# The first expert's down-projection to rank 128: fp32 matmuls against three passes of split operands, in eight of sixteen slots

**Profile.** The page is one execution under the profiler, slowest core; times in us unless marked ns, Lnnn a source line. Parts: engine busy times, 40 slices in busy tenths (PEclk is TensorE's granted clock), DMA queues, the critical chain, the costliest instruction groups (busy, mean ns, idle before and its releaser), DMA issues. The chain is left out here.

```text
span 969.1 us, 17609 instructions
## 1 busy us (share of the span) xinstructions
PE 919.5 (95%) x5060; PEld 698.9 (72%) x5067; DVE 685.0 (71%) x2098; ACT 555.7 (57%) x1255; POOL 592.3 (61%) x565
## 2 busy tenths in 40 slices
PE   6999999999999999999999999889998999989996
PEld 3777777777777767777767776568994676658996
DVE  5657678888888797888898787474542567665553
ACT  4444655766757577674664443135663676635663
POOL 5678868868577586776867876544441244552443
PEclk8899999999999999999999999999999999999999
DMA  6890000000000000000000000435544000005552
GB/s 182 356 404 2 1 1 1 1 1 1 1 1 1 1 1 1 2 0 1 12 1 12 13 1 27 146 105 179 180 148 119 2 13 23 24 32 152 179 178 87
DMA packets 39774, 62.74 MB, mean 65 GB/s; under 512 B 7073, under 2 KB 23266, under 8 KB 37504
## 3 DMA queue, kind: packets, MB, share of 16 engines
q1 hardware_dynamic: 35136, 53.08, 16.7%
q0 software_dynamic: 4544, 8.54, 2.6%
HBM read 34.68 MB, written 27.82 MB: 64 GB/s over the span
## 5 line engine op out<-in xcount | busy, mean ns | idle before, releaser
L384 PE MATMUL bank<-split 128*128 128x512 f32 x544 | 244.0, 448 | 5.8 <-POOL split L1816 3.0
L386 PE MATMUL bank<-split 128*128 128x512 f32 x544 | 214.9, 395 | 0.0
L385 PE MATMUL bank<-split 128*128 128x512 f32 x544 | 213.8, 393 | 0.0
L909 ACT ACTIVATE sil<-bank 128x512 f32<-128x512 f32 x128 | 76.0, 594 | 147.2 <-PE bank L386 146.7
L384 PEld LDWEIGHTS bank<-split 128*128 128x128 f32 x544 | 103.0, 189 | 36.0 <-issue 10.4
L385 PEld LDWEIGHTS bank<-split 128*128 128x128 f32 x544 | 103.4, 190 | 26.3 <-issue 10.5
L1295 DVE TENSOR_TENSOR act<-bank,sil 128x512 f32<-128x512 f32 x128 | 87.7, 685 | 48.3 <-PE bank L386 25.4
L386 PEld LDWEIGHTS bank<-split 128*128 128x128 f32 x544 | 102.9, 189 | 23.8
L1772 POOL TENSOR_TENSOR act<-act 128x512 f32<-128x512 f32 x64 | 88.6, 1384 | 27.9 <-DVE act L1301 27.7
L1778 POOL TENSOR_TENSOR split<-act,split 128x512 fp32r<-128x512 f32 x64 | 89.7, 1403 | 16.5 <-ACT split L976 16.2
L735 PE MATMUL bank<-xlT,e 128*128 128x128 f32 x624 | 84.2, 278 | 7.8 <-ACT hT_e L1172 4.5
(11 more groups left out here) (314 smaller groups left out, 2010.7 us busy)
## 6 DMA issues: line engine op xcount, KB each, us to landing
e<-e_dram SPq DMA_DIRECT2D x78, 256.0 KB
rows_in<-yw SPq DMA_DIRECT2D x17, 1056.0 KB, 17.9
xin<-rows_in SPq DMA_DIRECT2D x78, 66.0 KB
e<-e_dram SPq DMA_DIRECT2D x4, 512.0 KB, 7.9
x<-rows_out SPq DMA_DIRECT2D x8, 256.0 KB, 4.6
rows_in<-yw,slot_i POOLq DMA_INDIRECT x64, 2.3
rows_out<-ob,ids POOLq DMA_INDIRECT x39
out<-ob,ids POOLq DMA_INDIRECT x39
```

The lines of the kernel that those rows point to most:

```text
L384: mm(dst, w[0], m[0], start=start, stop=False, **more)
L385: mm(dst, w[0], m[1], start=False, stop=False, **more)
L386: return mm(dst, w[1], m[0], start=False, stop=stop, **more)
L909: af(sil[(k - 1) % 2][:, :], bank[BH1[STEPS[k - 1][0] % 2]][:, :], ACT.Silu).then_inc(silu_done.sem, 1)
```

**Timings so far.**

| | before |
|---|---|
| median of three runs | 973.28 us (968.89 to 973.43) |
| profiled execution, its own time / span | 970.89 / 969.1 us |
| TensorE matmul busy | 919.5 us (95%) |
| VectorE busy | 685.0 us (71%) |
| ScalarE busy | 555.7 us (57%) |
| GpSimd busy | 592.3 us (61%) |
| `value` in fp32 (L444) | 58.8 us busy, 128 records, mean 592 ns |

**Computes.**

```python
base1 = t @ w1.T
base3 = t @ w3.T
h1 = base1[None] + SCALING * jnp.einsum('etr,efr->etf', jnp.einsum('td,erd->etr', t, a1), b1)
h3 = base3[None] + SCALING * jnp.einsum('etr,efr->etf', jnp.einsum('td,erd->etr', t, a3), b3)
act = jax.nn.silu(h1) * h3
out_e = jnp.einsum('etf,df->etd', act, w2) + SCALING * jnp.einsum('etr,edr->etd', jnp.einsum('etf,erf->etr', act, a2), b2)
out = jnp.einsum('te,etd->td', weights, out_e)
```

**Modification.** In the eight slots with the attention's middle block, the four fp32 products of `value` become `mm3` on split activations `firsts[j]` and the already split `a2s`. ScalarE makes four high parts more in such a slot, GpSimd two low parts (j = 0, 1) and VectorE two (j = 2, 3). The masked `ua`, `ud` get two buffers each, so their wait changes; buffers are laid out anew; some semaphores are merged to make room.

```diff
+            firsts = [(part(47 + j), part((5, 6, 51, 52)[j])) for j in range(J)]
...
# TensorE
+                    n = s.a_up
                     for j in js:
-                        pe.wait_ge(*act_done(g, STEP[j, 0]))
-                        last = mm(bank[BV][:, :], a2[:, j, :], act0[j][:, :], start=j == 0, stop=j == J - 1)
+                        if n is None:
+                            pe.wait_ge(*act_done(g, STEP[j, 0]))
+                            last = mm(bank[BV][:, :], a2[:, j, :], act0[j][:, :], start=j == 0, stop=j == J - 1)
+                        else:
+                            pe.wait_ge(*(first_low(n, j + 1) if j < 2 else last_low(n, j - 1)))
+                            last = mm3(bank[BV][:, :], tuple(w[:, rows(j)] for w in a2s), firsts[j], j == 0, j == J - 1)
...
# ScalarE
+                def first_high_of(j):
+                    if s.a_up is None:
+                        return
+                    act.wait_ge(*act_done(g, STEP[j, 0]))
+                    act.wait_ge(*v_ready(g - 1, 1))
+                    af(firsts[j][0], act0[j][:, :], ACT.Copy).then_inc(first_high.sem, 1)
...
                 a_high()
+                first_high_of(0)
+                first_high_of(1)
                 silu(3)
...
                 mask(1)
+                first_high_of(2)
                 silu(6)
...
                 a_mid(1)
+                first_high_of(3)
                 a_gate(1)
...
# VectorE
+                def first_low_of(j):
+                    if s.a_up is None:
+                        return
+                    dve.wait_ge(*first_high(s.a_up, j + 1))
+                    v.tensor_tensor(firsts[j][1], act0[j][:, :], firsts[j][0].bitcast(F32), ALU.subtract
+                                    ).then_inc(last_low.sem, 1)
...
-                    dve.wait_ge(*u_low(q - 1))
-                    v.tensor_tensor(ua[i][:, :], u_bank(q, i)[:, :], mT0[:, :], ALU.mult).then_inc(u_masked.sem, 1)
+                    dve.wait_ge(*h3_ready(q - 2))
+                    v.tensor_tensor(ua[p][i], u_bank(q, i)[:, :], mT0[:, :], ALU.mult).then_inc(u_masked.sem, 1)
...
                 a_leaky(0)
+                first_low_of(2)
                 masked(0)
+                first_low_of(3)
                 act(7)
                 masked(1)
...
# GpSimd
+                def first_low_of(j):
+                    if s.a_up is None:
+                        return
+                    pool.wait_ge(*first_high(s.a_up, j + 1))
+                    pool.tensor_tensor(out=firsts[j][1], in0=act0[j][:, :], in1=firsts[j][0].bitcast(F32), op=ALU.subtract
+                                       ).then_inc(first_low.sem, 1)
...
                 total(1)
+                first_low_of(0)
                 sums_low(g, 0)
                 mask_diff()
                 sums_low(g, 1)
                 f_scale()
                 a_scale()
                 r_scale(s.r_stat)
+                first_low_of(1)
                 up_low(q, 0, 0)
```

More of the change, by code:

```diff
@@ L112, in build @@
         wT = [sb(f"wT{i}", [P, S]) for i in range(2)]
-        ua, ud = [sb(f"ua{k}", [P, S]) for k in range(2)], [sb(f"ud{k}", [P, S]) for k in range(2)]
         sil = [sb(f"sil{i}", [P, S]) for i in range(2)]
-        act0 = [sb(f"act0{j}", [P, S]) for j in range(J)]
         r1 = sb("r1", [P, S]); r2 = sb("r2", [P, S]); oT = sb("oT", [P, S])
-        w1, w3, b1, b3 = act0
         w2 = oT
@@ L159, in build @@
         yn_l = [yn_f, yn_a]
-        zT, pr_, pT = mT1, act0[0:2], act0[2:4]
         vu = [z, h2]
         nb_l = sb("nb_l", [P, T]); nmx = sb("nmx", [P, 2]); rs = sb("rs", [P, 2]); rsi = sb("rsi", [P, T])
-        with nc.sbuf_tensor("split", [P, 43 * S], F32R) as split:
+        with nc.sbuf_tensor("split", [P, 53 * S], F32R) as split:
             def part(n):
@@ L169, in parts @@
                 return part(n), part(n + 1)
[L171 to L178, removed]
+            w1s, w3s, b1s, b3s = (parts(17 + 2 * i) for i in range(4))
+            a1s, a3s = (tuple(split[:, 25 * S + (k + i) * P:25 * S + (k + i + 1) * P] for k in range(2)) for i in (0, 2))
+            ts = [parts(26), parts(28)]
+            uas, uds = ([[(part(30 + 4 * p + 2 * k + i), part(9 + 4 * p + 2 * k + i)) for i in range(2)] for p in range(2)] for k in range(2))
+            gs = [(part(38 + j), part(j)) for j in range(J)]
+            w2s, a2s = parts(42), parts(44)
+            hTs = part(46), part(4)
+            firsts = [(part(47 + j), part((5, 6, 51, 52)[j])) for j in range(J)]
         act1 = [sb(f"act1{j}", [P, S]) for j in range(J)]
+        hT = sb("hT", [P, S])
+        act0 = [sb(f"act0{j}", [P, S]) for j in range(J)]
         act_ = [act0, act1]
-        hT = sb("hT", [P, S])
+        with nc.sbuf_tensor("masked_u", [P, 8 * S], F32) as masked_u:
+            ua, ud = ([[masked_u[:, (4 * p + 2 * k + i) * S:(4 * p + 2 * k + i + 1) * S] for i in range(2)] for p in range(2)] for k in range(2))
+        w1, w3, b1, b3 = act0
+        zT, pr_, pT = mT1, act0[0:2], act0[2:4]
         yT = [tT, hT]
@@ L222, in build @@
         routing_constants, rows_zeroed = sem("routing_constants", 8 + E), sem("rows_zeroed")
-        prod_ready, prod_saved, scaled, hT_low, weight_high, weight_low, weight_rest = (
-            sem("prod_ready"), sem("prod_saved"), sem("scaled"), sem("hT_low"), sem("weight_high"), sem("weight_low"), sem("weight_rest"))
-        bn_f, stat_f, rstd_f, normed_f, ynT_f = sem("bn_f", 4), sem("stat_f"), sem("rstd_f", 2), sem("normed_f"), sem("ynT_f")
+        prod_ready, late_made, scaled, hT_low, weight_high, weight_low, weight_rest = (
+            sem("prod_ready"), sem("late_made"), sem("scaled"), sem("hT_low"), sem("weight_high"), sem("weight_low"), sem("weight_rest"))
+        bn_x, stat_f, rstd_f, normed_f, ynT_f = sem("bn_x", 4), sem("stat_f"), sem("rstd_f", 2), sem("normed_f"), sem("ynT_f")
         t_ready, t_low, logits_ready, top2_steps = sem("t_ready"), sem("t_low"), sem("logits_ready"), sem("top2_steps", 9)
-        onehots, delta, tanh_done, slot_w = sem("onehots", 2), sem("delta"), sem("tanh_done"), sem("slot_w", 2)
+        onehots, delta, slot_w = sem("onehots", 2), sem("delta"), sem("slot_w", 3)
         maskT_ready, maskT_saved, mdiff_ready = sem("maskT_ready", 3), sem("maskT_saved", 3), sem("mdiff_ready")
@@ L231, in build @@
         h1_ready, h3_ready, silu_done, act_done = (sem(n, 8) for n in ("h1_ready", "h3_ready", "silu_done", "act_done"))
-        weighted = sem("weighted", 4)
+        weighted, first_high, first_low, last_low = sem("weighted", 4), sem("first_high", 4), sem("first_low", 2), sem("last_low", 2)
         summed, sum_high, sum_low, v_ready, r_done, r_ready = sem("summed", 4), sem("sum_high", 4), sem("sum_low", 4), sem("v_ready", 2), sem("r_done", 2), sem("r_ready")
@@ L257, in build @@
         wts_in = [sem(f"wts_in{i}", 16) for i in range(WT)]
-        e2_loaded, eb2_steps = sem("e2_loaded"), sem("eb2_steps", 6)
+        e2_loaded = sem("e2_loaded")
         tile_T, xlT_saved, hid_ready, relu_act, relu_dve, o_ready, ob_ready = (
@@ L264, in build @@
         fetched = [sem(f"fetched{i}", 16) for i in range(NCH)]
-        bn_l, stat_l, rstd_l, normed_l, ynT_l = (
-            sem("bn_l", 4), sem("stat_l"), sem("rstd_l", 2), sem("normed_l"), sem("ynT_l"))
+        stat_l, rstd_l, normed_l, ynT_l = sem("stat_l"), sem("rstd_l", 2), sem("normed_l"), sem("ynT_l")
         yT_saved, zT_ready, zT_saved, v1_ready, v1_saved = (
@@ L401, in products @@
                 tr(bank[3][:, 0:E * J], eb1r[:, :], ident[0:E * J, 0:E * J]).then_inc(prod_ready.sem, 1)
-                pe.wait_ge(prod_saved.sem, 1)
+                pe.wait_ge(late_made.sem, 1)
                 mm(bank[2][:, 0:P], wq_l1[:, :], wak[:, :], start=True, stop=True).then_inc(prod_ready.sem, 1)
-                pe.wait_ge(prod_saved.sem, 4)
+                pe.wait_ge(late_made.sem, 4)
             def first_layer(s):
@@ L865, in _ @@
             keep_busy(9)
-            pe.wait_ge(*eb2_steps(0))
+            pe.wait_ge(late_made.sem, 10)
             pe.wait_ge(e2_loaded.sem, 16 * len(e2_loads))
@@ L893, in products @@
                 act.wait_ge(prod_ready.sem, 2)
-                af(wak[:, :], bank[0][:, 0:P], ACT.Copy).then_inc(prod_saved.sem, 1)
-                af(wuT[:, :], bank[1][:, 0:P], ACT.Copy).then_inc(prod_saved.sem, 1)
+                af(wak[:, :], bank[0][:, 0:P], ACT.Copy).then_inc(late_made.sem, 1)
+                af(wuT[:, :], bank[1][:, 0:P], ACT.Copy).then_inc(late_made.sem, 1)
                 act.wait_ge(prod_ready.sem, 3)
-                af(eb1T[:, :, :].rearrange("p e j -> p (e j)"), bank[3][:, 0:E * J], ACT.Copy).then_inc(prod_saved.sem, 1)
+                af(eb1T[:, :, :].rearrange("p e j -> p (e j)"), bank[3][:, 0:E * J], ACT.Copy).then_inc(late_made.sem, 1)
                 act.wait_ge(prod_ready.sem, 4)
-                af(gmat[:, :], bank[2][:, 0:P], ACT.Copy).then_inc(prod_saved.sem, 1)
```

(37 more changed lines are left out.)

**Predicted.** TensorE was taken to bound the kernel: six slots at 0.65 us and two at 0.27 us give 4.4 us, less about 1 us contention, so 973.3 - 3.4 is 969.9 us. Predicted 970.0 us, range 966.5 to 974.5 us.

**After the run.** The kernel needs nearly the same time, 0.34% less.

The changed kernel takes 967.8 us (median of 22 runs, 963.64 to 971.54). The kernel before, run beside it, takes 970.71 us (22 runs, 967.86 to 973.47). The ratio is 0.9966, with a 95% interval of 0.9956 to 0.9977: faster by 0.34%, some 3.3 us (the two medians lie 2.9 us apart). The 973.28 us of the three first runs of the kernel before was at the upper end of what it does.

The account below looks back on a forecast made before the run.

Parts of the forecast that it names:

- The rate: TensorE's four value products per slot: 3.44 us in fp32, 2.76 us as three passes, so 0.68 us less per slot.
- The saving: Whole kernel: 4.4 us kept by the eight slots, less about 1 us for contention, 3.4 us in all.
- Where the rest goes: Of at most 5.4 us in eight slots, TensorE's shorter program keeps 4.4 us, less about 1 us for contention.
- six slots without sorting: Changed slots that have no sorting: each keeps 0.65 us, from VectorE's wait of 0.69 us for TensorE.
- two with sorting: Changed slots with sorting: each keeps 0.27 us, since VectorE waits for TensorE only that long there.
- 1 us off for contention: Allowance over all eight slots: about 1 us of the 4.4 us is lost to contention.
- The step that failed: Limit per slot read from VectorE's wait for TensorE at the second values: 0.69 us, with sorting 0.27 us.
- VectorE's idle time of 0.69 us: VectorE's wait for TensorE at the second values, 0.69 us, taken to allow 0.65 us kept in slots without sorting.
- free of gaps: VectorE, behind its 2.07 us wait for TensorE, was said to run without a gap until the second values.
- VectorE's two subtractions: New VectorE work before its 2.07 us wait: about 0.7 us each, up to 1.7 us beside GpSimd; should just fit.
- the fear that they overrun it: VectorE's subtractions overrun 2.07 us by some 1.2 us: 0.5 us lost per slot, about 977 us; slower by over 0.5%: 0.13.

**Why the prediction came out, and which of its terms did not.**

**The main cause.** The kernel's first part is a pipeline of slots, one for each chunk of 512 tokens, and TensorE bounds them. In eight of them its four value products (the first expert's activations times `a2`) take 0.70 us less as three passes of split operands than in fp32: the stretch with the four and two other products fell from 4.82 to 4.12 us. With fp32 products put back on TensorE and all the new splitting left in, the kernel took 970.32 us, as before (970.7 us), ratio 0.9995; with the passes it was 967.8 us against 970.71 us. The gain is TensorE's alone. Of 8 x 0.70 = 5.6 us the slots keep 3.42 us; the rest goes to waits of TensorE for VectorE and GpSimd.

**The rate was right.** The prediction took 0.86 us for an fp32 product and 0.69 us for three passes, which is 0.68 us a slot; measured were 0.70 us. The Trainium skill, in "FP8 and Floating Point Precision", section "TensorE Precision Notes", says that a true fp32 product makes 4 passes through the array. An estimate from that, with passes of equal length, is that three passes save a quarter of the time; this trace shows a fifth (0.86 to 0.69 us), so it agrees in kind, and the measured distance is what a sum should use.

**The saving and the absolute time.** The prediction was 3.4 us less; the ratio of 0.9966 is 3.3 us. The predicted 970.0 us lies 2.2 us above the measured 967.8 us because it started from three runs with a median of 973.28 us, while 22 runs of the same kernel have 970.71 us.

**Where the rest goes was largely wrong, and the total was met by luck.** The prediction let six slots without sorting keep 0.65 us each (3.9 us) and two with sorting 0.27 us each (0.54 us), and took 1 us off for contention. The six kept 2.25 us: 0.56 to 0.58 us in four ordinary ones, -0.08 us in the fifth and +0.04 us in the sixth, which runs into the first sorting slot. The two kept 0.49 and 0.90 us, and 0.22 us were lost behind them. So the six kept 1.65 us less than predicted, the two 0.85 us more, and 0.78 us less was lost than was taken off: three errors that cancel.

The step that failed: the prediction looked for the limit only at VectorE's chain up to `z` (which it makes from the attention's output), from VectorE's idle time of 0.69 us there. It called that chain free of gaps; it has one of 0.16 us, and behind it starts anew from a product that TensorE issues ahead of the value products, so it does not come earlier by what these save. The first limit on it stands ahead of `z` and on another engine. TensorE's fourth down product needs a low sum from GpSimd, which stood behind a gated product that waits for VectorE's scan; its slack was some 0.6 us. With the gated product moved behind the low sum, three of the four ordinary slots became 0.70 us shorter than before, the whole saving, and all slots together took 408.73 us in place of 409.80 us. The prediction also took all slots without sorting for alike, and missed a copy of 1.25 us on VectorE in one of them, which already made TensorE wait 0.53 us before the change and 1.20 us after it. With that copy moved six slots earlier, the slot fell from 41.67 to 40.57 us. Why the slots with sorting kept more than 0.27 us was not tried.

**Contention was feared in the wrong place.** VectorE's two subtractions took 0.68 and 0.85 us, and its idle time for TensorE behind them fell from 2.07 to 0.68 us: they fitted, and the fear that they overrun it did not come true. The rows of VectorE after:

```profile
292.18 0.68 DVE L1323 TENSOR_TENSOR split<-act,split 128x512 fp32r<-128x512 f32 x1
...
293.98 0.85 DVE L1323 TENSOR_TENSOR split<-act,split 128x512 fp32r<-128x512 f32 x1
...
295.47 0.69 DVE L1317 TENSOR_TENSOR act<-act,wT 128x512 f32<-128x512 f32 x1
296.84 0.69 DVE L1382 TENSOR_TENSOR masked_u<-bank,mT 128x512 f32<-128x512 f32 x1 [0.68 <-PE bank L386]
...
299.01 1.75 DVE L1317 TENSOR_TENSOR act<-act,wT 128x512 f32<-128x512 f32 x1
```

GpSimd's rows of the same stretch show that it was idle from about 294.29 to 297.66 us and at work from then to 301.92 us:

```profile
292.99 1.30 POOL L1803 TENSOR_TENSOR split<-act,split 128x512 fp32r<-128x512 f32 x1
297.66 1.29 POOL L1848 TENSOR_TENSOR split<-masked_u,split 128x512 fp32r<-128x512 f32 x1 [3.38 <-ACT split L996]
298.92 1.29 POOL L1797 TENSOR_TENSOR act<-act 128x512 f32<-128x512 f32 x1
300.18 1.74 POOL L1848 TENSOR_TENSOR split<-masked_u,split 128x512 fp32r<-128x512 f32 x1
```

One and the same multiplication, `act` by `wT`, took 0.69 us at 295.47 us beside an idle GpSimd and 1.75 us at 299.01 us beside a working one; in that second place it took 1.71 us before the change as well. The Trainium skill, in "GPSIMD Engine Reference", section "Specifications", says that GpSimd shares its SBUF interfaces with VectorE and names contention with VectorE's instructions that have two SBUF inputs. The trace agrees with its 0.69 and 1.75 us. With the passes kept and the split work left out in seven slots, the slots as a whole took 0.61 us less than in the changed kernel, all of it from the first slot with sorting on. So the 1 us taken off was of the right order, but the loss does not fall at the two subtractions; why it falls where it does was not tried.

**What to carry to other kernels.**

In this kernel, when the bounding engine got shorter inside a loop, its saving was kept only up to the smallest slack at the places where it next waits for chains that start from instructions ahead of the saving: those chains do not come earlier in that round. So list every wait of that engine behind the saved stretch with its slack (the end of what it needs against its own start), not only the one where another engine waits for it; here the smallest was some 0.6 us against 0.70 us saved. And look at every slot for one-off work: a copy of 1.25 us took the whole gain of a slot. Work added to other engines was nearly free here where it fell into their own waits for the bounding engine.

**What the runs showed that was not expected.**

From one group of `oT` transposes to the next, VectorE was busy for 34.27 us of 41.13 us (83%) before and for 36.34 us of 40.55 us (90%) after. With GpSimd's gated product moved behind the low sum it was busy for 36.04 us of 40.43 us (89%), and that slot kept the whole 0.70 us. Busy time by stretch, before, after, and with the product moved:

```profile
284.43:325.56 41.13, 41.05 (x186) 29.81 (x185) 34.27 (x82) 28.28 (x57) 28.82 (x25) 1.00 0.00 1
283.45:324.00 40.55, 40.44 (x189) 30.53 (x188) 36.34 (x84) 30.15 (x61) 31.35 (x27) 1.00 0.00 1
282.69:323.12 40.43, 40.35 (x189) 30.53 (x188) 36.04 (x84) 30.17 (x61) 31.36 (x27) 1.00 0.00 1
```

An in-order engine at 89% was harmless here, and one row in the order of GpSimd, at 77% (31.35 of 40.55 us), was what cost 0.12 us a slot.
